# Reordering the start of an eight-core feed-forward/attention kernel: two weight blocks for the first four token tiles, and loads in two waves

## The edit

In the first half, l0 takes its first four steps in the order (block 0, tiles 0 to 3), (block 1, tiles 0 to 3), (block 0, tiles 4 to 7), (block 1, tiles 4 to 7); the other blocks keep their order. The transposes of tiles 0 to 3 stand ahead of it, and those of tiles 4 to 7 stand one by one behind the four bank groups of the second step. ScalarE's `rstd_of` and copies for tiles 4 to 7 move into its l0 loop, between the evictions of the first two steps. VectorE makes block 0 behind tile 3 and block 1 behind the statistics of tile 5 (before: behind tile 3's statistics and behind tile 7). The loads come in two waves: pages 0 to 3 and block 0 at once, over three queues; pages 4 to 7 and block 1 wait until block 0 has landed, and the pages of the second half (`pg`) until page 7 has.

```diff
@@ -73,6 +73,20 @@
 
 def chunk(ap, gc):
     return ap[gc * 128:(gc + 1) * 128, :]
+
+
+def l0_order(hp):
+
+
+    order = [(nb, th) for nb in range(8) for th in range(2)]
+    if hp == 0:
+        order[1], order[2] = order[2], order[1]
+    return order
+
+
+def l0_done(hp, nb):
+
+    return 64 * hp + (12 if hp == 0 and nb == 0 else 8 * (nb + 1))
 
 
 
@@ -322,6 +336,10 @@
         return (True, 3 * g + {0: 1, 4: 2, 5: 3}[i]) if i in (0, 4, 5) else \
             (False, 4 * g + {2: 1, 1: 2, 3: 3, 6: 4}[i])
 
+    def wait_d0(e, nb):
+
+        e.wait_ge(d_sub, nb + 1)
+
     def wait_x2(e, t):
 
         e.wait_ge(x2_st[t], 16)
@@ -365,15 +383,16 @@
         def load_page(e, c):
             e.dma_start(out=xh[:, c, :], in_=chunk(x_in, c)).then_inc(page_in[c], 16)
 
+        def load_u8_half(e, nb, i):
+            e.dma_start(out=u8[:, nb % 2, i, :], in_=k0_d[nb, i]).then_inc(u8_in[nb % 2], 16)
+
 
         @blk.sync
         def _(e):
             def load_u8(nb):
-                if nb >= 2:
-                    e.wait_ge(d_sub, nb - 1)
+                wait_d0(e, nb - 2)
                 for i in range(2):
-                    e.dma_start(out=u8[:, nb % 2, i, :], in_=k0_d[nb, i]
-                                ).then_inc(u8_in[nb % 2], 16)
+                    load_u8_half(e, nb, i)
 
             def load_stg(g):
 
@@ -463,11 +482,17 @@
                         x2_transpose(i - 3)
 
             e.dma_start(out=idn[:], in_=id_d).then_inc(id_in, 16)
-            for c in (0, 3, 6):
-                load_page(e, c)
+            load_page(e, 0)
+            load_u8_half(e, 0, 0)
+
+            e.wait_ge(u8_in[0], 32)
+            load_page(e, 4)
+            for i in range(2):
+                load_u8_half(e, 1, i)
+            load_page(e, 6)
             for hp in range(4):
                 if hp == 0:
-                    for nb in range(0, 4):
+                    for nb in range(2, 4):
                         load_u8(nb)
                     for nb in range(4):
                         load_u8(nb + 4)
...
@@ -633,8 +658,11 @@
                         load_xb(i + 1)
 
             e.dma_start(out=scol[:, 0:3], in_=sv_d).then_inc(sw_in, 16)
-            for c in (2, 5):
+            load_page(e, 2)
+            e.wait_ge(u8_in[0], 32)
+            for c in (5, 7):
                 load_page(e, c)
+            e.wait_ge(page_in[7], 16)
             for k in range(3):
                 load_pg(0, k)
             for hp in range(4):
@@ -697,44 +725,45 @@
 
             def l0(hp):
                 f, half = hp // 2, hp % 2
-                for nb in range(8):
-                    for th in range(2):
-                        if hp == 0 and nb == 0:
-                            for c in range(4 * th, 4 * th + 4):
-                                transposes(0, c)
-                        for q in range(4):
-                            k = nb * 8 + th * 4 + q
...
+                if hp == 0:
+                    for c in range(4):
+                        transposes(0, c)
+                for s, (nb, th) in enumerate(l0_order(hp)):
+                    for q in range(4):
+                        k = 4 * s + q
+                        b = L0_BANK[k % 7]
+                        if th == 0 and q == 0:
+                            if hp == 0:
+                                wait_d0(e, nb)
...
+                        if nb == 0 and q == 0:
+                            if hp == 0:
+                                e.wait_ge(tr_evac, 4 * th + 4)
...
+                        if k >= 7:
+                            e.wait_ge(ev0, 64 * hp + k - 6)
...
+                        for c in range(8):
+                            i = e.matmul(bank[b], d0w[:, nb % 3, c, q * 128:(q + 1) * 128],
+                                         xnf[:, c, th * 512:(th + 1) * 512],
+                                         start=(c == 0), stop=(c == 7))
+                        i.then_inc(mm0, 1)
+                        if hp == 0 and s == 1:
+                            transposes(0, 4 + q)
 
             L1_B = {"P1": R11, "P2": R21, "P3": R22, "P4": T4, "P5": T1, "P6": T2, "P7": T3}
 
...
@@ -957,25 +986,36 @@
                     e.activation(out=out, in_=k2s[:, q, :], func=AF.Identity,
                                  bias=halves[:, 0:1], saturate=False).then_inc(k2_a, 1)
 
+            def xn_out(c):
+
+                e.wait_ge(tr_done, c + 1)
+                e.activation(out=xnf[:, :, c * 128:(c + 1) * 128], in_=ps_t[:, :, :],
+                             func=AF.Copy).then_inc(tr_evac, 1)
+
             def l0(hp):
                 f, half = hp // 2, hp % 2
-                for nb in range(8):
-                    for th in range(2):
-                        for q in range(4):
-                            k = nb * 8 + th * 4 + q
-                            e.wait_ge(mm0, 64 * hp + k + 1)
-                            if hp == 2 and k == 4:
-
-                                for t in range(4, 8):
-                                    wait_x2(e, t)
-                            dst = ((R11, T1), (R21, R22))[q % 2][th]
-                            e.activation(out=act[:, dst, 2 * nb + q // 2, :],
-                                         in_=bank[L0_BANK[k % 7]], func=AF.Relu,
-                                         scale=deriv[:, 0:1]).then_inc(ev0, 1)
-                            if half == 0 and th == 0 and q == 0:
-                                rstd_of(f, 8 + nb)
-                            if hp == 0 and nb == 6 and th == 1 and q < 3:
-                                build(0, (0, 4, 5)[q])
+                for s, (nb, th) in enumerate(l0_order(hp)):
+                    for q in range(4):
+                        k = 4 * s + q
+                        e.wait_ge(mm0, 64 * hp + k + 1)
+                        if hp == 2 and k == 4:
+
+                            for t in range(4, 8):
+                                wait_x2(e, t)
+                        dst = ((R11, T1), (R21, R22))[q % 2][th]
+                        e.activation(out=act[:, dst, 2 * nb + q // 2, :],
+                                     in_=bank[L0_BANK[k % 7]], func=AF.Relu,
+                                     scale=deriv[:, 0:1]).then_inc(ev0, 1)
+                        if hp == 0 and k in (0, 2, 3):
+                            rstd_of(0, (5, None, 6, 7)[k])
+                        if hp == 0 and s == 1:
+                            xn_out(4 + q)
+                        if half == 0 and q == 0 and s % 2 == (2 if hp == 0 and nb < 2 else 0):
+                            rstd_of(f, 8 + nb)
+                        if hp == 0 and s == 2 and q % 2 == 0:
+                            rstd_of(0, 8 + q // 2)
+                        if hp == 0 and nb == 6 and th == 1 and q < 3:
+                            build(0, (0, 4, 5)[q])
 
             def l1(hp):
                 f, half = hp // 2, hp % 2
@@ -1122,17 +1162,14 @@
                     if 0 <= j < NT:
                         at_out(2 * j + 1)
 
-            for c in (1, 4, 7):
-                load_page(e, c)
+            load_page(e, 1)
+            load_page(e, 3)
+            load_u8_half(e, 0, 1)
             e.wait_ge(setup_dve, 12)
-            for c in range(9):
-                if c < 8:
-                    rstd_of(0, c)
-                if c:
-
-                    e.wait_ge(tr_done, c)
-                    e.activation(out=xnf[:, :, (c - 1) * 128:c * 128], in_=ps_t[:, :, :],
-                                 func=AF.Copy).then_inc(tr_evac, 1)
+            rstd_of(0, 0)
+            for c in range(4):
+                rstd_of(0, c + 1)
+                xn_out(c)
             for hp in range(4):
                 l0(hp)
                 l1(hp)
@@ -1179,7 +1216,7 @@
             def make_d0(nb):
                 e.wait_ge(u8_in[nb % 2], 32 * (nb // 2 + 1))
                 if nb >= 3:
-                    e.wait_ge(mm0, 8 * (nb - 2))
+                    e.wait_ge(mm0, l0_done(0, nb - 3))
                     e.wait_ge(d_kept[nb % 3], 16 * (nb // 3))
                 e.tensor_tensor(out=d0w[:, nb % 3, :, :],
                                 in0=u8[:, nb % 2, 0, :].rearrange("p (c n) -> p c n", n=512),
@@ -1190,7 +1227,7 @@
 
                 n = 32 * hp + 4 * nb
                 sl = slice(2 * nb, 2 * nb + 2)
-                e.wait_ge(ev0, 64 * hp + 8 * (nb + 1))
+                e.wait_ge(ev0, l0_done(hp, nb))
                 if nb % 2 == 0:
 
                     for t in (XS.index(nb // 2), XS.index(4 + nb // 2)):
...
@@ -1543,12 +1580,14 @@
                             op=ALU.mult).then_inc(setup_dve, 1)
             for c in range(8):
                 stats(0, c)
-                if c:
+                if c and c != 4:
                     apply(0, c - 1)
-                if c == 4:
+                if c == 3:
+                    apply(0, 3)
                     make_d0(0)
+                if c == 5:
+                    make_d0(1)
             apply(0, 7)
-            make_d0(1)
```

(39 more changed lines are left out.)

## What the kernel has to compute

```python
def _conn_dense(kernel_bool, x):
    w = jnp.where(kernel_bool, jnp.float32(1.0), jnp.float32(-1.0))
    return x @ w

def _L0_ffn_ref(x, k0, k1, k2, s0, s1, s2):
    h = jnp.concatenate([x, -x], axis=-1)
    h = s0 * _conn_dense(k0, h)          # 2048 -> 4096
    h = jax.nn.relu(h) * 2
    h = s1 * _conn_dense(k1, h)          # 4096 -> 4096
    h = jax.nn.relu(h) * 2
    return s2 * _conn_dense(k2, h)       # 4096 -> 1024

x = x + 0.5 * _L0_ffn_ref(_layernorm(x), ...)
x = x + _L0_attn_ref(_layernorm(x), ...)
x = x + 0.5 * _L0_ffn_ref(_layernorm(x), ...)
```

## The kernel as it stood

| | before |
|---|---|
| time, median of 3 runs | 2746.01 us (2745.47 to 2747.81) |
| the profiled execution's own time | 2745.41 us |
| its span on the slowest core (core 6) | 2743.9 us |
| spans of the eight cores | 2736.1 to 2743.9 us |
| TensorE busy (matmul) | 2655.6 us, 97% |
| VectorE / ScalarE / GpSimd busy | 965.1 / 692.6 / 174.7 us |
| chain that ended last, by engine | PE 88%, DVE 4%, DMA 4%, issue 3%, ACT 1% |

### Its profile

How to read it: one execution, slowest core, us unless ns; L and a number is a source line. 1 busy time by engine, 2 the same in 40 slices (tenths; PEclk the granted TensorE clock), 3 DMA queues, 4 the chain that set the end, 5 groups by cost and what they waited for, 6 DMA issues and landing times.

```text
span 2743.9 us, 35369 instructions; the slowest of 8 cores (2736.1 to 2743.9 us)
## 1 busy us (share of the span) xinstructions
PE 2655.6 (97%) x12848; PEld 1203.0 (44%) x12880; DVE 965.1 (35%) x1235; ACT 692.6 (25%) x1139; POOL 174.7 (6%) x303
## 2 busy tenths in 40 slices
PE   5999999999999999997889899999999999999998
PEld 2444444444444444443344344444444444444443
DVE  6666666441211111335777431111133121111142
ACT  3444445202311111104455341111110331111110
POOL 0022222200000000001000000000000000000000
PEclk9999999999999999999999999999999999999999
DMA  6665545554044444564432523222235202222243
GB/s 188 161 191 168 175 154 165 145 151 144 16 100 100 100 98 99 142 196 104 100 74 67 155 64 99 76 76 77 77 96 186 92 23 77 77 77 77 77 127 107
DMA packets 174776, 307.50 MB, mean 112 GB/s; under 512 B 73232, under 2 KB 73232, under 8 KB 173840
## 3 DMA queue, kind: packets, MB, share of 16 engines
q1 hardware_dynamic: 141504, 175.71, 24.2%
q0 software_dynamic: 32672, 127.95, 15.1%
q10 hardware_dynamic: 432, 1.57, 0.2%
HBM read 229.68 MB, written 77.59 MB: 112 GB/s over the span
## 4 chain that ended last, share of the span: by engine, by line
PE 88%; DVE 4%; DMA 4%; issue 3%; ACT 1%; DVEq 0%; POOL 0%; SPq 0%; ACTq 0%; POOLq 0%
PE ps L775 56%; PE ps L734 15%; PE ps L823 14%; PE ps L852 3%; DMA qtr<-qn 1%; DMA u<-k 1%; DMA wl<-k2c_scr 1%; DVE qsm L1443 0%; DVE qmx L1430 0%; DVE abn L1398 0%; DVE abn L1399 0%; DMA xst<-x_scr 0%; DMA pg<-x_scr 0%; DVE xb L1484 0%; DMA k2c_scr<-k2ob 0%
## 5 line engine op out<-in xcount | busy, mean ns | idle before, releaser
L775 PE MATMUL ps<-act,wl 128*128 128x512 f16 x7168 | 1548.5, 379 | 1.7 <-DVE act L1209 1.2
L775 PEld LDWEIGHTS ps<-act,wl 128*128 128x128 fp8e4 x7168 | 701.0, 98 | 848.5 <-issue 3.9
L734 PE MATMUL ps<-xnf,d0w 128*128 128x512 f16 x2048 | 447.3, 382 | 10.0 <-DVE d0w L1184 7.7
L734 PEld LDWEIGHTS ps<-xnf,d0w 128*128 128x128 fp8e4 x2048 | 201.2, 98 | 255.2 <-issue 16.8
L972 ACT ACTIVATE act<-ps,deriv 128x512 f16<-128x512 f32 x256 | 174.1, 687 | 406.0 <-PE ps L734 406.0
L823 PE MATMUL ps<-wl,hid 128*128 128x512 fp8e4 x1024 | 223.0, 379 | 3.2 <-DMA wl<-k2c_scr 3.2
L1008 ACT ACTIVATE hid<-tmp,deriv 128x512 f16<-128x512 f32 x64 | 45.9, 718 | 559.9 <-DVE tmp L1300 559.9
L1289 DVE TENSOR_TENSOR tmp<-ps,tmp 128x512 f32<-128x512 f32 x64 | 44.3, 691 | 377.8 <-PE ps L775 374.8
L823 PE MATMUL ps<-wl,act 128*128 128x512 fp8e4 x768 | 167.1, 379 | 0.0
L1295 DVE TENSOR_TENSOR tmp<-ps,tmp 128x512 f32<-128x512 f32 x64 | 44.2, 691 | 321.4 <-PE ps L775 321.4
L823 PEld LDWEIGHTS ps<-wl,hid 128*128 128x128 f16 x1024 | 99.9, 98 | 124.9 <-issue 5.0
(11 more groups left out here) (125 smaller groups left out, 1476.9 us busy)
## 6 DMA issues: line engine op xcount, KB each, us to landing
wl<-k1c_scr SPq DMA_DIRECT2D x336, 256.0 KB, 2.6
k1c_scr<-wl POOLq DMA_DIRECT2D x112, 256.0 KB, 2.8
wl<-k2c_scr SPq DMA_DIRECT2D x112, 256.0 KB, 5.2
stg<-k SPq DMA_DIRECT2D x64, 256.0 KB, 6.1
d0w<-d_scr SPq DMA_DIRECT2D x24, 512.0 KB, 3.9
xh<-x_in POOLq DMA_DIRECT2D x18, 512.0 KB, 9.5
u<-k SPq DMA_DIRECT2D x16, 512.0 KB, 6.4
x_scr<-xh POOLq DMA_DIRECT2D x16, 512.0 KB, 4.1
```

The lines of the kernel that those rows point to most:

```text
L734: i = e.matmul(bank[b], d0w[:, nb % 3, c, q * 128:(q + 1) * 128], xnf[:, c, th * 512:(th + 1) * 512], start=(c == 0), stop=(c == 7))
L775: m = e.matmul(bank[b], wl1[:, slot(hp, r), c, :], act[:, L1_B[p], c, :], start=(i < 3 and c == 0), stop=(c == 15), skip_group_check=True)
```

## Forecast, written ahead of the run

TensorE was taken to bound nearly the whole span; step three of l0 near 48.6 us instead of 57.2 us saves 8.6 us, all reaching the end. Forecast 2737.5 us, between 2734 and 2742; faster 0.8, same 0.16, slower 0.04.

## Timing with the edit

About level: a run takes 0.28% less time than it did.

| | before | after |
|---|---|---|
| time, median of 11 runs each | 2746.65 us | 2739.22 us |
| median of 10 and of 9 of them (see below) | 2746.33 us | 2738.02 us |
| ratio to before, 95% interval | | 0.9972 (0.9963 to 0.9981) |
| span of the slowest core, profiled execution | 2743.9 us | 2736.5 us |
| first l0 matmul, mean of 8 cores | 30.32 us | 29.29 us |

The kernel became 0.28% faster: by the ratio 7.7 us, between 5.2 and 10.2 us. In some executions of any of these programs one die runs at a lower clock; the ratios and the second row leave those out.

A forecast was written before the change was run, and what follows sets the result against it.

The forecast's parts named there:

- the saving reaches the end: Whole span: TensorE bounds nearly all of it, so what is saved at the outset should reach the end undiminished.
- the start would gain only little: Start of l0: tile 4's deviation precedes tile 3's copy in ScalarE's queue; start near 29 us, only 2 us sooner.
- two terms: Before l0: block 0 ready at 25.4 us; tile 4's statistics and deviation behind the subtraction, 2.6 us for both.
- the slow restart: Before, behind the 8.0 us transpose wait: first ten weight loads 0.42 us apart, later ones 0.215 us; about 2 us more.
- The step that was mis-sized: In l0, 64 matmuls done: near 57.2 us before (48.20 plus 4.2 plus 22 times 0.215), about 48.6 us after.
- the forecast's 8.6 us: Gain at l0's third step: about 48.6 us, where the same point before came near 57.2 us.
- The prediction's own sums: l0 start near 29 us, plus 9.3, 6.9, four transposes of 0.5 and 1.3 us, given as about 48.6 us.
- The landing of the first wave: Loads ahead of l0: the first wave, 3 MB, lands at about 13.8 us; VectorE, not the load, sets block 0.
- What would have undone the gain: Page 4 lands late in the second wave, l0 starts near 40 us instead of 29 us, time about 2748 us.

## Review

### Why the prediction was right, and by how much its size was off

**The main cause.** The kernel became faster by about 7.5 us because TensorE no longer stands still between the first and the second 32 matmuls of the layer. Before, tiles 4 to 7 were transposed there, each tile's transposes waiting for ScalarE's copy of the tile ahead of it out of a single bank. Now 32 matmuls of the second weight block stand there, with one tile's transpose behind each eight of them. From the first matmul of the layer to the next layer the cores took 122.6 us on the mean before and 116.1 us after. With the transposes put back in one row, and all else left as changed, it was 122.5 us, the next layer started 6.6 us later, and the time was within 0.2% of before (ratio 0.9995, 0.9984 to 1.0005). With the new order and the old loads it was 115.9 us. So of the 7.5 us some 6.5 are won inside the layer by the order, and the remaining 1.0 us is the earlier start of the layer (30.3 to 29.3 us). Neither half of the change gives this alone: with the new order and the old loads the next layer started 3.8 us sooner, with the new loads and the old order 2.9 us, with both 7.5 us.

**The forecast that the saving reaches the end** held: from the second layer's first matmul to the end the cores took 2587.45 us on the mean before and 2587.52 us after, and between 2586.4 and 2586.9 us in the four variants that were tried. What was won at the outset was neither lost nor multiplied later. That fits a TensorE busy for 97% of the span; of the forty slices in the profile's page before, the one from 1.23 to 1.30 ms shows it busy for only seven tenths, and all others behind the first for eight or more.

**The forecast that the start would gain only little, as ScalarE's queue holds it,** held. VectorE began block 0's subtraction 4.1 us sooner on the mean (25.64 to 21.55 us), but the layer started 1.0 us sooner: the copy of tile 3 stands behind tile 4's deviation in ScalarE's queue, and that waits for statistics that stand behind the subtraction in VectorE's. With the copy put first the layer started at 26.3 us. With the new loads and the old order, where these statistics come ahead of the subtraction, it started at 27.1 us. The new order thus gives back most of what the loads win: 3.2 us sooner with the loads alone, 2.95 us later with the order alone, 1.0 us sooner with both. The forecast was 2 us sooner, from 30.86 us on the slowest core to near 29 us. The layer did start at 29.17 us on the profiled core, in part by luck, as two terms missed in opposite directions: block 0 was ready at 25.85 us and not at 25.4, and tile 4's statistics and deviation took 2.2 us behind it and not 2.6.

**The forecast of the slow restart, about 2 us,** held. After the wait with its four short transposes the first ten matmuls stood 0.42 us apart and the later ones 0.215 us, and the granted clock showed 0.50 and then 0.69 of 2.4 GHz in two stretches of 4 us. The Trainium skill, page "TensorE: Matmul & The Clock Gate", section "Wait — 56ns, not 53.3ns?", gives 426.7 and 215.7 ns from start to start for 512 columns at the two clocks; the trace agrees. After the change the clock stayed at 1.00 over a wait of 1.5 us, and the 448 matmuls behind it took 0.216 us each. On the mean, the 480 matmuls from the second step on took 105.62 us before; at the rate after (448 in 96.69 us) they would have taken 103.60 us, so the restart cost 2.0 us. With the transposes in a row it came back, with 2.04 us. So of the order's 6.5 us, 2.0 are clock and 4.5 are waiting. Another slow start of about 2 us is left as it was: behind a wait of 5.6 us the first 40 matmuls of the layer still took 10.79 us, where 40 at 0.216 us are 8.6 us. Their first weight loads stood 0.43 us apart, as in the restart, but the granted clock shows 1.00 from 28 to 34 us, so what slows them is not shown.

**The step that was mis-sized** is the state of the kernel before from which the gain was counted. The third step was forecast to start at 48.6 us and started at 48.4 us on the profiled core, 48.7 us on the mean. But the same point in the kernel before (64 matmuls done) was put at 57.2 us from the slowest core alone, where the second step started at 48.20 us. The mean of its cores was 47.31 us, which puts that point at 56.2 us (47.31 plus 32 times 0.216 plus the restart's 2.0). The difference is 7.5 us, not the forecast's 8.6 us. (The prediction's own sums come to 57.1 and 48.5 us as written, which leaves the 8.6 us as it is.) The measured time cannot tell 7.5 from 8.6 us: it fell by 7.7 us by the ratio, with an interval of 5.2 to 10.2 us. Only the traces tell them apart, one execution of each kernel, in which the next layer's start differs from core to core by 1.6 us before and 3.3 us after.

**The landing of the first wave** was forecast for 13.8 us; on the profiled core block 0's second half landed at 15.2 us (issued at 2.00 us, 13.2 us under way). This changed nothing, as VectorE was not free for it until 21.4 us. The Trainium skill, page "DMA: Bandwidth & Descriptors", section "Issuing engines are not separate DMA queues", says that loads started from different engines share the same 16 DMA engines and interleave. The trace agrees: block 0, asked for at 4.3 us before, took 21.8 us in the chain of waits, with 7.5 MB of loads asked for in all, and with 3 MB in the first wave its second half took 13.2 us. The rows are the chain before (start us, us, what) and the load after (KB, us from issue to landing):

```profile
4.32 21.77 DMA u<-k
```

```profile
u<-k ACTq DMA_DIRECT2D x1, 512.0 KB, 13.2
```

**What would have undone the gain**, page 4 landing late in the second wave, did not happen: after the change VectorE took up its statistics right behind block 0's subtraction, without a wait, on all eight cores (25.0 to 27.1 us), and with the new loads and the old order already at 18.5 to 21.3 us.

### What to carry to other kernels

Where a serial hand-over between two engines (transpose, copy, transpose) stands between two stretches of matmuls, put matmuls that need none of it between its links, even if that means taking the next weight block early; here this removed most of the wait, and the slow clock behind it. When loads are brought forward, look for what stands ahead of the consumer in each in-order queue: here a small operation for the next tile held back the layer's start by 3 us, though of that only 1.1 us reached the next layer when the copy was put ahead of it. And count a gain on the mean of the cores rather than on the slowest one of a single profile: here the two differed by about 1 us.

### What the runs showed of the hardware that was not expected

A load of 1.5 KB (three scalars for each of 128 partitions) holds VectorE's first work. Issued at 1.6 us beside pages of 512 KB, it took 6.8 to 9.2 us on the eight cores. The timeline of VectorE after, on the slowest core:

```profile
9.60 0.17 DVE L1562 TENSOR_SCALAR deriv<-scol 128x2 f32<-128x2 f32 x1 [8.25 <-DMA scol<-sv]
...
10.91 0.69 DVE L1195 BATCH_NORM_STATS2 bns<-xh 128x6 f32<-128x512 f32 x1
```

VectorE's first operation on it came between 8.48 and 10.94 us on the eight cores, and on seven of them the first statistics followed 1.31 to 1.32 us later and block 0's subtraction 10.5 us after those. On the eighth core they followed 1.98 us later, 0.61 us of it a wait for page 0. On all eight cores l0 started 18.26 to 18.27 us after the first statistics, so whatever delays these delays l0. An earlier landing of this load was not tried. It could bring little: page 0 itself landed only 0.1 to 1.2 us ahead of the first statistics, 0.6 us on the mean.
